# Centring output weights once instead of subtracting means after each residual, in four stages of a six-stage network

## What was changed

The output matrix of each of the four stages has its mean over the 256 output channels taken off once, and so have the two biases (`bo` and `b_proj`) that are added after it. X has zero mean over the channels wherever it leaves a LayerNorm, so the residual sum then has zero mean as well, and its mean product and subtraction are dropped. The gated stage also drops the mean and the centring of its own first norm of X. The closing stage pulls the preparation of the later weights forward by one body or more and centres the later projection and its bias in its last two bodies; R has two buffers there. The diff leaves out declarations of buffers and semaphores.

```diff
@@ -722,8 +722,11 @@
-        R, XSQ = (pc.sb(n, [P, C2, NT]) for n in ("r", "xsq"))
-        XC = pair("xc", [P, C2, NT])
+        XSQ = pc.sb("xsq", [P, C2, NT])
...
@@ -737,7 +740,7 @@
-        FOLD_BODIES = {5: 0, 6: 2, 7: 4, 8: 6}
+        FOLD_BODIES = {4: 0, 5: 2, 6: 4, 7: 6}
...
@@ -768,6 +771,9 @@
         @block.gpsimd
         def _(pool):
+            pool.wait_ge(later_loaded, LATER_LOADS)
+            nc.gpsimd.partition_all_reduce(b_sum[:], later.b_pr[:], P, bass.bass_isa.ReduceOp.add).then_inc(b_summed, 1)
+            pool.wait_ge(b_summed, 1)
             pool.wait_ge(prepared, 2)
             nc.gpsimd.partition_all_reduce(later.amax_all[:], later.amax[:], P, bass.bass_isa.ReduceOp.max).then_inc(amax_ready, 1)
...
@@ -801,22 +807,13 @@
 
             def outputs(t):
                 if t == 0:
-                    pe.wait_ge(wo_folded, C2)
+                    pe.wait_ge(wo_folded, C2 + 3)
                 pe.wait_ge(on_done, t + 1)
                 for c in range(C2):
                     for kk in range(C2):
                         mm = nc.tensor.matmul(ps_o[t % 2][:, c, :], Wo[:, kk, P * c:P * c + P], ON[t % 2][:, kk, :],
                                               start=(kk == 0), stop=(kk == C2 - 1))
                 mm.then_inc(o_psum, 1)
-
-            def last_mean(t):
-                pe.wait_ge(resid, t + 1)
-                if t >= 1:
-                    pe.wait_ge(centred[1], t)
-                pe.wait_ge(fold_used, folds_by(t + 1))
-                for c in range(C2):
-                    mm = nc.tensor.matmul(ps_m[1][:], ones_mean[:], R[:, c, :], start=(c == 0), stop=(c == C2 - 1))
-                mm.then_inc(mean_psum[1], 1)
...
@@ -843,7 +840,7 @@
 
             for n in range(FIRST, LAST + 1):
                 if n in FOLD_BODIES:
-                    pe.wait_ge(centred[1], n - 1)
+                    pe.wait_ge(fold_used, folds_by(n - 1))
                     fold(FOLD_BODIES[n], 1)
                 if 0 <= n - 2:
                     last_var(n - 2)
@@ -856,15 +853,13 @@
                     first_var(n)
                 if n + 1 < TILES:
                     turn(n + 1)
-                if 0 <= n - 1 < TILES:
-                    last_mean(n - 1)
                 if n + 1 < TILES:
                     first_mean(n + 1)
...
         @block.scalar
         def _(act):
             def square(which, t, out, src):
-                act.wait_ge(centred[which], t + 1)
+                act.wait_ge(resid if which else centred[0], t + 1)
                 nc.scalar.activation(out, src, ACT.Square).then_inc(squared[which], 1)
...
@@ -889,7 +884,7 @@
                 if 0 <= n - 2:
                     root(1, n - 2)
                 if 0 <= n - 1 < TILES:
-                    square(1, n - 1, XSQ[:], XC[(n - 1) % 2][:])
+                    square(1, n - 1, XSQ[:], R[(n - 1) % 2][:])
                 if n + 1 < TILES:
                     square(0, n + 1, OSQ[(n + 1) % 2][:], ON[(n + 1) % 2][:])
@@ -914,15 +909,13 @@
 
             def residual(t):
                 dve.wait_ge(o_psum, t + 1)
-                nc.vector.tensor_tensor(R[:], ps_o[t % 2][:], X[:, :, NT * t:NT * t + NT], ALU.add).then_inc(resid, 1)
-
-            def last_centre(t):
-                dve.wait_ge(mean_psum[1], t + 1)
-                nc.vector.tensor_tensor(XC[t % 2][:], R[:], bc(ps_m[1][:]), ALU.subtract).then_inc(centred[1], 1)
+                if t >= 2:
+                    dve.wait_ge(x_done, t - 1)
+                nc.vector.tensor_tensor(R[t % 2][:], ps_o[t % 2][:], X[:, :, NT * t:NT * t + NT], ALU.add).then_inc(resid, 1)
 
             def last_scale(t):
                 dve.wait_ge(rstd_done[1], t + 1)
-                nc.vector.tensor_tensor(X[:, :, NT * t:NT * t + NT], XC[t % 2][:], bc(rstd[1][:]), ALU.mult).then_inc(x_done, 1)
+                nc.vector.tensor_tensor(X[:, :, NT * t:NT * t + NT], R[t % 2][:], bc(rstd[1][:]), ALU.mult).then_inc(x_done, 1)
...
@@ -957,24 +950,40 @@
                     src = ps_m[bank][:]
                 nc.vector.scalar_tensor_tensor(out=dst, in0=src, scalar=2.0, in1=dst, op0=ALU.mult, op1=ALU.add).then_inc(fold_used, 1)
 
+            def later_means():
+                dve.wait_ge(fold_used, 8)
+                nc.vector.tensor_reduce(later_sum[:], later.w_pr[:], AX.X, ALU.add).then_inc(later_centred, 1)
+                dve.wait_ge(b_summed, 1)
+                nc.vector.tensor_reduce(b_mean[:], b_sum[:], AX.X, ALU.add).then_inc(later_centred, 1)
+                dve.wait_ge(later_centred, 2)
+                nc.vector.tensor_scalar(later_sum[:], later_sum[:], -1.0 / D, None, ALU.mult).then_inc(later_centred, 1)
+                nc.vector.tensor_scalar(b_mean[:], b_mean[:], -1.0 / D, None, ALU.mult).then_inc(later_centred, 1)
+
+            def centre_later():
+                dve.wait_ge(later_centred, 4)
+                nc.vector.tensor_tensor(later.w_pr[:], later.w_pr[:], later_sum[:].unsqueeze(2).to_broadcast([P, 8, D]), ALU.add).then_inc(later_centred, 1)
+                nc.vector.tensor_scalar(later.b_pr[:], later.b_pr[:], b_mean[:, 0:1], None, ALU.add).then_inc(later_centred, 1)
+
             def prepare(n):
                 if n == 1:
                     dve.wait_ge(later_loaded, LATER_LOADS)
                     largest(0, later.w_fc)
+                    largest(1, later.w_pr)
                 if n == 2:
-                    largest(1, later.w_pr)
-                if n == 3:
                     steps()
                     to_grid(0, later.w_fc)
+                    from_grid(0, later.w_fc)
+                if n == 3:
+                    rescale(0, later.w_fc)
+                    to_grid(1, later.w_pr)
                 if n == 4:
-                    from_grid(0, later.w_fc)
-                    rescale(0, later.w_fc)
+                    from_grid(1, later.w_pr)
                 if n == 5:
-                    to_grid(1, later.w_pr)
-                if n == 6:
-                    from_grid(1, later.w_pr)
-                if n == 7:
                     rescale(1, later.w_pr)
+                if n == 8:
+                    later_means()
+                if n == 9:
+                    centre_later()
                 if n in FOLD_BODIES:
                     add_fold(FOLD_BODIES[n], 1)
                     add_fold(FOLD_BODIES[n] + 1, 0)
@@ -990,8 +999,12 @@
                     dve.wait_ge(wo_loaded, 16 * 16)
                     for c in range(C2):
                         nc.vector.tensor_scalar(Wo[:, c, :], Wo[:, c, :], norm_w[:, c:c + 1], None, ALU.mult).then_inc(wo_folded, 1)
-                if 0 <= n - 1 < TILES:
-                    last_centre(n - 1)
+                    dve.wait_ge(wo_folded, C2)
+                    nc.vector.tensor_reduce(wo_sum[:], Wo[:], AX.X, ALU.add).then_inc(wo_folded, 1)
+                    dve.wait_ge(wo_folded, C2 + 1)
+                    nc.vector.tensor_scalar(wo_sum[:], wo_sum[:], -1.0 / D, None, ALU.mult).then_inc(wo_folded, 1)
+                    dve.wait_ge(wo_folded, C2 + 2)
+                    nc.vector.tensor_tensor(Wo[:], Wo[:], wo_sum[:].unsqueeze(2).to_broadcast([P, C2, D]), ALU.add).then_inc(wo_folded, 1)
                 if n + 1 < TILES:
                     first_centre(n + 1)
                 if 0 <= n < TILES:
...
@@ -1057,8 +1072,8 @@
@@ -1073,12 +1088,12 @@
             if t < 0:
                 kv = [("k", 0), ("k", 1)] + [("v", bt) for bt in range(BATCH)]
                 if gated:
-                    return ["cmean", "cvar"] + [("bias", v, c) for v in "qkvg" for c in range(C2)] + kv + ["m0", "s0"] + q2
+                    return ["cmean", "cvar"] + [("bias", v, c) for v in "qkvg" for c in range(C2)] + kv + ["s0"] + q2
                 return kv + q2
             if t > TILES:
-                return ["m1", "s1"]
+                return ["s1"]
             old, post, cur, nxt = t >= 2, t >= 1, t < TILES, t < TILES - 1
-            keys = (["m1"] if old else []) + (g2 if gated and cur else []) + (["m0"] if gated and nxt else [])
+            keys = list(g2) if gated and cur else []
             keys += (["s1"] if old else []) + (["s0"] if gated and nxt else []) + ([] if gated or not nxt else q2[:1])
             keys += (y if post else []) + ([] if gated or not nxt else q2[1:])
             keys += (q2 if gated and nxt else []) + (o if post else [])
...
@@ -1129,6 +1144,12 @@
             for hh in range(2):
                 nc.gpsimd.memset(pair_mask[KEYS * hh:KEYS * hh + KEYS, DH * hh:DH * hh + DH], 1.0).then_inc(masks_done, 1)
 
+            if not gated:
+                pool.wait_ge(loaded, LOADED)
+                pool.wait_ge(masks_done, 6)
+                nc.gpsimd.partition_all_reduce(bo_sum[:], V["bo"][:], P, bass.bass_isa.ReduceOp.add).then_inc(bo_summed, 1)
+                pool.wait_ge(bo_summed, 1)
...
@@ -1145,10 +1166,6 @@
-
-            def mean(t, which, src):
-                dst, sem = wait_free(pe, t, f"m{which}")
```

(94 more changed lines are left out.)

## The computation

```python
def _layernorm(x):                       # over the 256 channels
    mu = mean(x, -1); var = mean((x - mu) ** 2, -1)
    return (x - mu) * rsqrt(var + 1e-05)

x = _layernorm(x + L0_attn(x))                                  # delta rule
x = _layernorm(x + L0_xattn(x, ctx))                            # "xg", gated
x = _layernorm(x + L0_ffn(x))                                   # eight experts
x = _layernorm(x + L1_attn(x))                                  # recurrence; "recC" closes it
x = _layernorm(x + L1_xattn(x, ctx))                            # "xp", plain
x = _layernorm(x + L1_ffn(x))                                   # "ffn"

# L0_xattn:  qn = layernorm(q) * qln_g + qln_b;  q = qn @ Wq.T;  k, v from layernorm(ctx)
#            (softmax(q k / 4) v) * sigmoid(qn @ Wg.T + bg)  @ Wo.T
# L1_attn:   o = layernorm(o * gate) * norm_w;  o @ Wo
# L1_xattn:  softmax(...) v  @ Wo.T + bo
# L1_ffn:    gelu(x @ fq(W_fc) + b_fc + 2 * lora) -> h @ fq(W_proj) + b_proj + 2 * lora
#            fq rounds to 255 steps of max|W| / 127
```

## Baseline

| what | before |
|---|---|
| median of three runs | 3359.01 us |
| the profiled execution | 3371.23 us |
| its span in the profile | 3369.5 us |
| TensorE busy | 2431.9 us, 72% of the span |
| VectorE busy | 1715.8 us, 51% |
| ScalarE busy | 1246.2 us, 37% |
| GpSimd busy | 378.6 us, 11% |

### Profiler output for the unedited kernel

How to read it: one execution, slowest core, us unless ns; L and a number is a source line. 1 busy time by engine, 2 the same in 40 slices (tenths; PEclk the granted TensorE clock), 3 DMA queues, 4 the chain that set the end, 5 groups by cost and what they waited for, 6 DMA issues and landing times. The chain is left out here.

```text
span 3369.5 us, 70775 instructions
## 1 busy us (share of the span) xinstructions
PE 2431.9 (72%) x30130; PEld 1512.9 (45%) x30131; DVE 1715.8 (51%) x2260; ACT 1246.2 (37%) x1744; POOL 378.6 (11%) x243
## 2 busy tenths in 40 slices
PE   5762188787667887088885796577777677777998
PEld 2322066677433444056663453355555533433443
DVE  4771722175635674311113434989989454774122
ACT  3662122346245654023332354333333243444232
POOL 1773000000001221300003100000000000321000
PEclk9875588798778998599998798665556588898999
DMA  3115154100110001500001233112110040000000
GB/s 122 75 75 151 31 116 102 64 1 1 37 32 0 0 1 74 189 27 28 28 28 50 86 139 135 52 44 68 44 45 18 20 131 16 0 1 0 13 19 19
DMA packets 200434, 175.26 MB, mean 52 GB/s; under 512 B 43120, under 2 KB 170688, under 8 KB 199648
## 3 DMA queue, kind: packets, MB, share of 16 engines
q1 hardware_dynamic: 197088, 162.79, 15.9%
q0 software_dynamic: 3072, 8.39, 0.8%
HBM read 101.90 MB, written 69.21 MB: 51 GB/s over the span
## 5 line engine op out<-in xcount | busy, mean ns | idle before, releaser
L1842 PE MATMUL moeC_ps_h<-moe_W,top_x_stream 128*128 x320 | 150.3, 613 | 44.3 <-ACT top_x_stream L1893 44.3
L399 PE MATMUL recB_ps_e<-recB_prod,recB_pick_head 128*32 128x224 f32 (+7 forms) x2048 | 128.2, 416 | 69.3 <-DVE recB_prod L625 66.1
L625 DVE TENSOR_TENSOR recB_prod<-recB_aq,recB_decayed 128x2048 f32<-128x2048 f32 (+14 forms) x120 | 163.6, 1363 | 16.4 <-DVE recB_decayed L619 1.0
L1941 DVE TENSOR_TENSOR top_x_stream<-moeC_ps_y,top_x_stream 128x256 f32<-128x256 f32 x40 | 17.0, 425 | 285.8 <-PE moeC_ps_y L1861 285.8
L1861 PE MATMUL moeC_ps_y<-moe_W,top_x_stream 128*128 x640 | 144.8, 379 | 2.6 <-ACT top_x_stream L1906 2.6
L450 PE MATMUL recB_ps_scan<-recB_R,recB_ZT 64*32 64x32 f32 x4096 | 102.3, 258 | 51.5 <-ACT recB_R L530 20.6
L1861 PEld LDWEIGHTS moeC_ps_y<-moe_W,top_x_stream 128*128 128x128 f32 x640 | 121.6, 190 | 35.9 <-issue 21.5
L399 PEld LDWEIGHTS recB_ps_e<-recB_prod,recB_pick_head 128*32 128x32 f32 x2048 | 76.3, 154 | 102.6 <-issue 84.7
L450 PEld LDWEIGHTS recB_ps_scan<-recB_R,recB_ZT 64*32 64x32 f32 x4096 | 92.2, 180 | 66.6 <-issue 52.2
L3097 PE MATMUL ffn_ps_h<-top_x_stream,later_w_fc 128*128 (+1 forms) x256 | 115.2, 604 | 5.0 <-ACTq L3136 5.0
L530 ACT ACTIVATE recB_R<-recB_ps_scan 64x512 f32<-64x512 f32 x128 | 70.3, 593 | 126.7 <-PE recB_ps_scan L437 126.6
(11 more groups left out here) (501 smaller groups left out, 5619.0 us busy)
## 6 DMA issues: line engine op xcount, KB each, us to landing
moe_W<-in_L_ffn_w SPq DMA_DIRECT2D x16, 1024.0 KB, 12.1
sorted_in<-top_zeros SPq DMA_DIRECT2D x1, 5120.0 KB, 26.9
top_x_stream<-sorted_in SPq DMA_DIRECT2D x40, 128.0 KB, 2.1
sorted_out<-top_x_stream SPq DMA_DIRECT2D x40, 128.0 KB, 1.7
top_x_stream<-in_x SPq DMA_DIRECT2D x1, 4096.0 KB
del_vb<-delA_vb SPq DMA_DIRECT2D x8, 512.0 KB, 2.7
del_q<-delA_y_q SPq DMA_DIRECT2D x8, 512.0 KB, 3.5
del_k<-delA_y_k SPq DMA_DIRECT2D x8, 512.0 KB, 4.3
```

The costliest lines, as they stand in the source:

```text
L399: mm = nc.tensor.matmul(out[rows32(2 * odd + a)], pick_head[:, b, :], two[:, :, C2 * b + a, :, odd, 1:1 + CH - d], start=(b == 0), stop=(b ...
L625: nc.vector.tensor_tensor(out[:, :, :, 0:1 + L], both(aq_in[q][:])[:, :, :, d - 1:CH], decayed[:, :, 0:1 + L].unsqueeze(1).to_broadcast([P ...
L1842: mm = nc.tensor.matmul(ps_h[q][:, 512 * n:512 * n + 512], rowsT[:, q, c, :], W1[:, ds(e, 1), c, 512 * n:512 * n + 512].rearrange("p e f - ...
```

## Forecast, written ahead of the run

TensorE was taken as the chain in feed-forward, nearly so in gated and closing, VectorE leading in plain attention. Stages 15 + 28 + 11 + 10 = 64 us, kept as 60: 3299 us, range 3285 to 3318 us.

## Measured

The kernel now needs 1.1% less time.

The changed kernel takes 3323.7 us (median of four runs, 3319.07 to 3324.71) against 3360.62 us before (four runs, 3358.37 to 3365.65): a ratio of 0.9885, interval 0.9868 to 0.9903. It is 37 us faster, where 60 were forecast, and lies above the range. The profiled execution took 3324.01 us, its span is 3322.2 us.

A forecast was written before the change was run, and what follows sets the result against it.

The forecast's parts named there:

- Feed-forward: Feed-forward stage: TensorE is the whole chain; seven 1.72 us products, 12.0 us, plus bare last product and subtraction, about 15 us.
- Gated attention: Gated stage: TensorE busy 82 of 98 us, second-chunk scores queue behind both mean products; some 28 us go.
- two terms: Gated stage: sixteen mean products at 27.5 us, and the bare subtraction at either end; together some 28 us.
- Closing of the recurrence: Closing stage: TensorE busy 52.2 of 54 us; eight products 13.8 us, taken as 11 us after pressed weight quantising and added work.
- Plain attention: Plain stage: VectorE leads into the second chunk; each tile gives back about 1.16 us, the end some 3 us; 10 us.
- The centring of weights and bias ahead of the loop: Plain stage, one-time work on weights and bias: costs about 2 us, taken off that stage's gain.
- My strongest way to end slower: Attention and closing: releases on VectorE, quantising stalls, bare centrings, lower TensorE clock; 73 us lost, near 3368 us; slower: chance 0.01.

## Afterwards

### Why the prediction was wrong: the removed products were cover for waits in three of four stages

The direction was right: the kernel is 37 us faster, 3323.7 us against 3360.6. The forecast was 3299 us, with a range up to 3318. It priced most of the removed products at their full time. The main cause of the smaller gain is that outside the feed-forward stage most of that time had only filled waits of TensorE: put back unread, fourteen products cost 10.9 us in the gated stage, eight cost nothing in the closing of the recurrence (133.0 us against 134.7), and seven cost next to nothing in plain attention (265.8 us against 265.6).

**Feed-forward: right.** I had said that TensorE is the whole chain and a product is worth its 1.72 us, with product and subtraction bare at the end, 15 us in all. Measured: 14.4 us, a tile down from 30.90 to 29.18 us. In its steady tiles TensorE never waits and is the whole chain, and the stage gave more than a third of the measured gain.

**Gated attention: two terms were mis-sized, and their errors partly cancelled.** I took sixteen products of 1.72 us as wholly on the path, with the two bare subtractions 28 us; measured 23.2. In the steady tiles the period had been 35.1 to 36.4 us and fell only to 34.13. There TensorE now waits where it had worked; after the change, in that stage (start us, us, instruction, idle ahead of it):

```profile
1186.29 1.09 PE L1247 MATMUL xg_ps_t<-top_ident,xg_PN 128*128 128x128 f32 x8 [0.46 <-POOL xg_PN L1157]
1188.97 3.67 PE L1167 MATMUL xg_bank<-xg_SQ,top_ones_mean 128*128 128x512 f32 x8 [1.59 <-ACT xg_SQ L1298]
```

With both products put back in the loop, unread and without the subtractions, a period was 34.75 us (once 36.12): 3.4 us of products cost 0.6 us. Fourteen of the sixteen were back then, 24 us at my price, and the stage took 337.9 us instead of 327.0: they were worth 10.9 us. The other 12.3 us of the gain, from 350.2 us before, came with the rest of the change, which I had priced at some 4 us; in the loop alone 5.4 us came without any product removed, where I had put the subtractions at nothing. That 23.2 lies as near to 28 as it does is luck.

The seven periods between the first and the last residual gave back 9.6 us, what follows the last residual 3.3 us, and 10.3 us came from before the first residual (109.0 us down to 98.7), more than the three products (5.2 us) and the bare subtraction (1.2 us) there. With two of the three put back it was 105.4 us: 6.7 us for 3.4 us of products. The first two tiles before the change show a reason: the product of the next tile's mean also waited there for its bank:

```profile
1037.35 1.98 PE L1146 MATMUL xg_bank<-top_x_stream,top_ones_mean 128*128 128x512 f32 x4 [2.08 <-ACTq L1305]
...
1062.55 3.31 PE L1146 MATMUL xg_bank<-top_x_stream,top_ones_mean 128*128 128x512 f32 x4 [2.03 <-ACTq L1305]
```

How the 5.4 us of the loop divide between the subtractions, the bank waits and the clock was not separated. Each of these stage times is of one execution.

**Closing of the recurrence: wrong step.** I had read "TensorE busy 52.2 of 54 us" as "every product is worth its time", 13.8 us less some for the weights' preparation. Measured 5.3 us, and nearly nothing of it in the steady tiles: 12.17 us before, 12.12 after. The dropped product had stood between the transposes and a product that needs VectorE's gate of those transposes; without it TensorE waits 1.39 us there. With the product put back, unread, in all eight tiles a period grew by 0.07 us, and the stage took 133.0 us instead of 134.7, the whole kernel 3320.8 us. An engine busy 97% of a stretch can still be following another one's chain, when its order happens to fill each wait. What was gained lies at the end: 3.4 us between the last two residuals and 4.8 us behind the last, while 1.8 us more went by ahead of the first, and the six periods between took 1.1 us more, as one low-rank part had moved into them from the end. So these rows give none of the 5.3 us to the product itself; they came with the subtraction and the new order, which no run separated. That the product's absence costs time at the end rests on one execution of each kernel: behind a wait of 4.19 us in one piece, 2.47 us with the product, the same twelve passes took 8.24 us instead of 5.42, at a granted clock of 0.66 instead of 1.00.

**Plain attention: wrong step, and the largest miss.** I had let VectorE lead into the second chunk of scores, so that its subtraction would come back in each tile, with some 3 us more at the end, 10 us in all. Measured: 2.6 us longer. The end did give back, 5.6 us behind the last residual, but the seven periods of the loop grew from 184.4 to 192.65 us. The loop of the stage does not pass through that chunk. It goes from the residual by the first chunk's maxima, subtraction and the sums of the last chunk to GpSimd's multiplication, then by TensorE's transposes, variance product, queries and third chunk of scores, and on by VectorE and the fourth chunk; neither the dropped product nor the dropped subtraction is on it. A tile at full clock took 26.99 us with both of them in it, before the change, and 26.99 us without the subtraction, in the changed kernel with two unread products. So nothing could be gained in the loop, and something was lost: the wait for GpSimd grew from 1.83 to 3.55 us, that for VectorE's copies from 1.94 to 3.93 us. Behind the first the granted clock was 0.52, which is 1.2 of 2.4 GHz nearly all along, so that four passes took 3.48 us instead of 1.88; behind the second it was 0.67 over 4.07 us, and four passes took 2.43 us instead of 1.98. The centring of weights and bias ahead of the loop, for which I had taken off 2 us, cost nothing: VectorE did it in a wait for the first scores, which had been 3.87 us and became 1.54; the time up to the first residual stayed at 62.5 and 62.4 us.

The main cause of the outcome is thus shown from both sides. Where TensorE was the chain, the products came back whole. Elsewhere they had filled waits, in part in the gated stage and wholly in the other two, and in the plain stage, where they were gone, TensorE also ran slower behind its longer waits. With one unread product put back ahead of the wait for GpSimd and another in the wait for VectorE's copies, seven of each, the plain stage took 249.6 us instead of 265.6 and the kernel 3308.9 us instead of 3323.7, on chips whose kernel before was 3366.6 and 3360.6. With the first of them alone the kernel took 3324.8 us; with that one moved behind the wait, 3344.7 us on the same chip: what counts is less its 1.72 us of work than where it stands.

The rows of the plain stage agree in kind with the Trainium skill, "TensorE: Matmul & The Clock Gate", section "HAM oscillation — how this bites in real kernels": a loop whose TensorE bursts are parted by waits, for transfers in its example, can have its clock fall and rise in every round. The windows at 0.52 and 1.00 within one tile show such a fall and rise, here behind waits for other engines.

My strongest way to end slower named a granted clock that falls with the lower load, at a loss of 73 us over three stages. The clock did fall, from 0.90 to 0.87 over the plain stage and from 0.93 to 0.90 over the loop of the gated one; over the closing stage it was 0.88 both times, and the steady tiles of the feed-forward stage stayed at 1.00. Its cost was far smaller than 73 us: in the plain stage it goes with the 8.3 us by which the loop grew. The two fillers recovered 16 us, more than was lost, as some tiles before the change had been slow too. And the load did not decide, as the same products at two places, 3324.8 and 3344.7 us, show. I had set the clock aside as unlikely and given it no term in the sum: that step failed as well.

### What to carry to other kernels

Before pricing work that is taken off an engine, read the instruction behind it: if it waits for a result that the removed work did not delay, the work was cover and is worth nothing, however busy the engine looks. Here only the stage whose chain ran unbroken on one engine gave back the whole. When TensorE's waits get longer in one piece, look at the granted clock of the next products; it may pay to move useful work, or even unread passes, into the wait.

### What the runs showed of the hardware

- Adding fourteen products of four passes that nobody reads to the plain stage of the changed kernel made it faster: 3308.9 us against 3323.7, with the granted clock of the plain stage 0.93 instead of 0.87.
- The lower clock also followed shorter waits, and not always. In the plain stage before the change, the queries took 1.98 us behind a wait of 1.94 us in one tile and 3.78 us behind 1.95 us in another. With one filler they took 3.54 us behind 2.90 us, and with both 1.98 us behind 1.00 us in four tiles running. In the loop the two fillers worked only together: 191.0 and 190.7 us with one, 176.98 with both, 192.65 with none.
- The same code took 192.65 us over seven periods of the plain stage in one profile and 197.3 us in another (the kernel with the unread product back in the closing stage), so a term of a few us that rests on the clock can't be read from one execution.
